# Small constant bf16 matmuls ahead of each sum of five edge sweeps and of the second attention pass of a graph network

**Profiler page.** How to read it: one execution, slowest core, us unless ns; L and a number is a source line. 1 busy time by engine, 2 the same in 40 slices (tenths; PEclk the granted TensorE clock), 3 DMA queues, 4 the chain that set the end, 5 groups by cost and what they waited for, 6 DMA issues and landing times.

```text
span 9031.7 us, 112686 instructions
## 1 busy us (share of the span) xinstructions
PE 7215.9 (80%) x23913; PEld 4080.5 (45%) x23913; DVE 5475.8 (61%) x20533; ACT 2698.1 (30%) x8799; POOL 5984.9 (66%) x6282
## 2 busy tenths in 40 slices
PE   8937888798888878888788774888868888788881
PEld 5524555444444434444333332555533333566661
DVE  7836666543444444444444445666668888777778
ACT  4721111121111101111000000222257777566661
POOL 5777777401777767777677764777747777777660
PEclk9968988799999989999766666999989999787775
DMA  1003333434555555555433343333430000333332
GB/s 50 3 19 97 105 106 106 87 122 140 148 159 158 157 121 158 157 158 158 105 105 105 105 96 106 105 105 105 101 37 3 3 3 3 89 101 99 98 98 43
DMA packets 484011, 862.56 MB, mean 96 GB/s; under 512 B 136119, under 2 KB 322332, under 8 KB 483230
## 3 DMA queue, kind: packets, MB, share of 16 engines
q0 software_dynamic: 280352, 659.02, 29.0%
q10 hardware_dynamic: 112912, 109.31, 3.7%
q1 hardware_dynamic: 90094, 87.02, 3.0%
HBM read 678.72 MB, written 176.19 MB: 95 GB/s over the span
## 4 chain that ended last, share of the span: by engine, by line
PE 54%; DMA 14%; issue 12%; POOL 10%; DVE 8%; ACT 2%; DVEq 0%; SPq 0%; ACTq 0%; POOLq 0%
PE ps L915 18%; DMA g<-rel_d,edges 10%; PE ps L1236 7%; PE ps L1251 7%; POOL g L608 6%; PE ps L1126 4%; PE ps L1093 4%; POOL slots_d L594 4%; PE ps L1263 2%; DMA g<-rows_d,edges 2%; PE ps L1237 2%; DVE AY L1534 2%; PE ps L1257 2%; DMA g<-src_logit_d,edges 1%; PE ps L1216 1%
## 5 line engine op out<-in xcount | busy, mean ns | idle before, releaser
L608 POOL DMA_INDIRECT g<-rel_d,edges x2496 | 2363.3, 947 | 1318.8 <-DMA rel_d<-g 491.5
L1534 DVE TENSOR_TENSOR AY<-AY,ps 128x256 f32 (+1 forms) x4160 | 1752.6, 421 | 2362.0 <-PE ps L915 2338.8
L915 PE MATMUL ps<-g,rows 128*128 128x256 f32 (+1 forms) x4160 | 1501.1, 465 | 562.6 <-DVE oh L1517 177.5
L915 PE MATMUL ps<-g,oh 128*128 128x256 f32 (+1 forms) x4160 | 1506.1, 470 | 351.6 <-issue 128.5
L915 PEld LDWEIGHTS ps<-g,rows 128*128 128x128 f32 x4160 | 769.0, 215 | 1299.2 <-DVE oh L1517 558.2
L915 PEld LDWEIGHTS ps<-g,oh 128*128 128x128 f32 x4160 | 804.5, 221 | 958.4 <-issue 449.1
L608 POOL DMA_INDIRECT g<-att_d,edges x832 | 810.5, 974 | 340.4 <-PE ps L1251 221.7
L608 POOL DMA_INDIRECT g<-rows_d,edges x832 | 796.1, 957 | 358.3 <-issue 138.0
L608 POOL DMA_INDIRECT g<-src_logit_d,edges x832 | 794.1, 954 | 341.5 <-issue 174.0
L1236 PE MATMUL ps<-AY,ones 128*128 128x512 f32 x1664 | 883.8, 614 | 149.1 <-ACT AY L850 111.1
L608 POOL DMA_INDIRECT g<-in_x,edges x832 | 788.7, 948 | 282.7 <-PE ps L915 163.2
(11 more groups left out here) (336 smaller groups left out, 9996.4 us busy)
## 6 DMA issues: line engine op xcount, KB each, us to landing
rel_d<-wt ACTq DMA_DIRECT2D x392, 256.0 KB, 2.5
rel_d<-g SPq DMA_DIRECT2D x49, 1024.0 KB, 4.4
g<-rel_d,edges POOLq DMA_INDIRECT x2496, 2.8
g<-in_x,edges POOLq DMA_INDIRECT x832, 2.8
g<-rows_d,edges POOLq DMA_INDIRECT x832, 2.8
g<-src_logit_d,edges POOLq DMA_INDIRECT x832, 2.4
g<-att_d,edges POOLq DMA_INDIRECT x832, 2.8
slots_d<-AY,g POOLq DMA_INDIRECT x441, 2.1
```

Of the source, the lines that this page charges most:

```text
L608: pool.indirect_dma_start(out=g[:, j, 0:width], out_offset=None, in_=table, in_offset=bass.IndirectOffsetOnAxis(ap=edges[:, word, c:c + 1] ...
L915: pe.matmul(sum_slot(order, j), one_hot_at(j % OHS), g[:, j, 0:width], start=True, stop=True).then_inc(s_mm, 1)
L1534: dve.tensor_tensor(tile_at(A, t, width), tile_at(A, t, width), sum_slot(order, j), ALU.add)\
```

**Old kernel.**

- time, median of 3 (us): 9020.36 (9018.48 to 9022.09)
- profiled execution, time / span (us): 9033.52 / 9031.7
- granted TensorE clock, mean of the span: 0.865 of full speed
- TensorE matmuls busy: 7215.9 us (80%), 23913 records
- GpSimd busy: 5984.9 us (66%), 6282 instructions
- VectorE busy: 5475.8 us (61%)
- ScalarE busy: 2698.1 us (30%)
- chain that ended last, by engine: PE 54%, DMA 14%, issue 12%, POOL 10%, DVE 8%, ACT 2%

**Task.**

```python
# L0: one sweep          agg = segment_sum(h[src], dst);  gelu(agg @ wr.T + br + h @ wroot.T) @ w2.T ...
# L1: three sweeps       xr = einsum('nd,rde->rne', x, W_rel[l]);  agg = segment_sum(xr[edge_type, src], dst)
#                        x = relu(agg + x @ W_root[l] + bias[l])
# L2: one sweep          red = segment_sum(h[src] + relvectors[edge_rel], dst);  gru_cell(red, h, ...)
# L3: two passes         e = leaky_relu(a_src[src] + a_dst[dst]);  m = segment_max(e, dst)
#                        ex = exp(e - m[dst]);  denom = segment_sum(ex, dst)
#                        out = segment_sum(h[src] * (ex / denom[dst]), dst)
# after each layer: x = layernorm(x + layer(x))
```

**Change tried.** Ahead of every sum TensorE now runs two to four matmuls (3, 2, 2, 4, 2 for the sweeps of order 0 to 4, and 4 for the second pass) of a constant 128x128 bf16 weight by a constant 128x256 bf16 operand, both read from the tile `ones`. They write into the part of PSUM that the sum writes next, and the sum overwrites them. The wait for a free part of PSUM moves ahead of them, and the waits for the rows and the one-hot matrix stay behind them.

```diff
+WARM = (3, 2, 2, 4, 2, 4)
...
+            warm_w = ones[:, :].bitcast(BF16)
+
+            def keep_warm(o, times):
+
+                for _ in range(times):
+                    pe.matmul(o, warm_w[:, 0:P], warm_w, start=True, stop=True)
+
             def sum_chunk(order, width, i, j):
                 c = NCH * order + U * i + j
-                pe.wait_ge(s_oh, c + 1)
-                pe.wait_ge(s_g[j], 16 * (CI * order + i + 1))
                 if not order:
                     pe.wait_ge(s_add, U + c - BANKS + 1)
                 elif j % 2 == 0:
                     pe.wait_ge(s_add, U + c - SLOTS + 2)
+                keep_warm(sum_slot(order, j)[:, 0:D], WARM[order])
+                pe.wait_ge(s_oh, c + 1)
+                pe.wait_ge(s_g[j], 16 * (CI * order + i + 1))
                 pe.matmul(sum_slot(order, j), one_hot_at(j % OHS), g[:, j, 0:width],
                           start=True, stop=True).then_inc(s_mm, 1)
...
                     if due(k, 9):
                         c, j, r = U * i + k - 9, (k - 9) % U, (k - 9) % RING2
+                        pe.wait_ge(s_add3, U + c - BANKS + 1)
+                        keep_warm(ps[:, j % BANKS, 0:D], WARM[5])
                         pe.wait_ge(s_wr, c + 1)
                         pe.wait_ge(s_wr_act, c + 1)
-                        pe.wait_ge(s_add3, U + c - BANKS + 1)
                         pe.matmul(ps[:, j % BANKS, 0:W3], ohb[:, j, :], wrow[:, r, :], start=True, stop=True)\
                             .then_inc(s_mm3, 1)
```

**Outcome.** New time over old: 1.0065, so slower.

The changed kernel took 9080.99 us (9064.71 to 9088.48, 8 runs) against 9022.16 us of the kernel before in the same session: a ratio of 1.0065, with a 95% interval of 1.0054 to 1.0076.

A forecast was written before the change was run, and what follows sets the result against it. The prediction took the gathers to bound the sweeps, and TensorE with its falling clock the second pass. It summed 9020 - 90 (second pass) + 35 (orders 1, 2 and 4) = 8965 us, range 8895 to 9060.

The forecast's parts named there:

- a gain of 90 us in the second attention pass: Second pass: 1.39 - 1.27 us over 832 chunks wins 100 us, counted as 90 for waits on other engines.
- 35 us lost in the sweeps: Orders 1, 2 and 4: added matmuls could cost perhaps 40, 40 and 60 us; counted as 35 us for the three together.
- the clock and the still time: Second pass: TensorE no longer idles, the clock stays at full speed, and a chunk takes 0.78 + 0.49 = 1.27 us.
- The price of a matmul: Added matmuls of 256 columns: about 0.12 us each, from 0.19 us for 392 columns; four add 0.49 us a chunk.
- The sweeps: Gathers set the pace at about 1.25 us each, whatever the clock; orders 0 and 3 stay as they are.
- the prediction had 1.33: Order 4: two more matmuls raise TensorE's busy time from 1.09 to 1.33 us a chunk, above the gathers' 1.26.
- The slower way that was named: Orders 1, 2 and 4 turn to TensorE's pace, losing 140 us against 90 won: about 9070 us; chance of slower 0.26.

**Why the prediction was wrong.**

The prediction was 8965 us, a gain of 90 us in the second attention pass less 35 us lost in the sweeps; the kernel became 59 us slower.

**Main cause.** In the second pass the four added matmuls per chunk cost TensorE more time than the better clock gave back. TensorE works there in trips of 16 chunks, and at the head of each it stands still for 3 to 3.6 us while 16 bucket numbers are loaded into registers. Before, a chunk at full clock mostly took 0.95 us, VectorE's pace, so that 16 chunks and the still time came to about 18.8 us (an estimate, 16 x 0.95 + 3.6); after, TensorE took 1.125 us a chunk, and 16 x 1.125 + 3.2 = 21.2 us. That is 2.4 us more, and over the 19.9 us that GpSimd needs for 16 gathers. The rest of a trip, mostly chunks at half clock, fell from 3.2 us (22.0, which is 1144 / 52, less 18.8) to 1.8 us (23.0, which is 1196 / 52, less 21.2): 1.4 us given back. The difference, 1.0 us in each of 52 trips, is the 52 us by which the pass grew. Three runs show where the loss lies. With the matmuls of the second pass alone taken out the kernel took 9015.9 us, the time of before. With two matmuls per chunk in place of four it took 8956.5 us, 0.73% less than before, and the pass 1076 us. With four, but without the register load (every chunk then uses bucket 0), the pass took 1059 us and the kernel 8946.4 us.

**What the added matmuls give and cost.** Without them the second pass had a mean clock of 0.77 to 0.86 in stretches of 200 us; with two of them 0.91 to 0.92, with four 0.90 to 0.93. So the first two bought all the clock that matmuls at this place bought. Nor did they lengthen a chunk at full clock: most chunks took 0.95 us with none and with two, because TensorE had been waiting for VectorE. With four a chunk took 1.125 us. Two shortened the pass from 1144 us (1122 us in another execution without them) to 1076 us; the other two lengthened it by 120 us.

**The step that failed: the clock and the still time.** The prediction set 1.27 us a chunk at full clock against the 1.39 us measured before, "if the clock stays at full speed, as I expect of an engine that no longer idles". The pass took 1.44 us a chunk (1196 / 832). TensorE does idle, by an instruction of its own queue: the added matmuls stand behind it and cannot fill its time. That is 3.2 / 16 = 0.20 us a chunk, and 1.8 / 16 = 0.11 us of half clock besides. Both terms were missing. The first could be read in the trace of the kernel before, where TensorE's waits ahead of the pass's sums were put down to "issue", waiting for nothing that the profile shows (total us, times, longest):

```profile
PE ps L1251 <- issue: 185.0, 55, 3.6
```

The kernel has a register load at the head of each trip of 16 chunks. Adding only that term to the predicted chunk, 1.27 + 0.20 = 1.47 us, would have given a slower kernel.

**The price of a matmul** was set too high, at 0.12 us, from matmuls of 392 columns in another stage. Four were to lengthen TensorE's chunk at full clock by 0.49 us, and lengthened it by 1.125 - 0.78 = 0.345 us, or by 0.175 us against the 0.95 us of most chunks. The slip was on the harmless side: with the true price and no still time, the pass would have gone at the gathers' pace, as it did with the load taken out.

**The sweeps** were read rightly as going at the gathers' pace, about 1.25 us a chunk at any clock. The 35 us counted for the sweeps that mix sums and dense products did not come: with the sweeps' matmuls alone the kernel took 9015.9 us, a ratio of 0.9997 (0.9988 to 1.0007). In the sweep of the recurrent layer TensorE's busy time went from 172.76 to 195.20 us of 200, at 159 chunks both times. That is 1.23 us a chunk where the prediction had 1.33, again by the price of a matmul, and under the gathers' 1.26.

**The slower way that was named**, about 9070 us, came near in time by chance and had the wrong place: it lost in the sweeps and won in the second pass.

**The loss at half clock.** The Trainium skill, page "TensorE: Matmul & The Clock Gate", section "HAM oscillation — how this bites in real kernels", tells of a loop in which a wait in every tile lets the clock fall each time, and counts the loss as half of the throttled time. The trace agrees on the loss: at a mean clock of 0.91 (7800 to 8700 us) 18% of the time, 4.1 of 23.0 us, is at half rate, so 2.1 us would be lost, where 23.0 - 21.2 = 1.8 us is left over. It differs in that the clock did not fall each time: 14 of 50 trips stayed at full clock through a still time of 3 us.

**Not settled.** TensorE's and VectorE's register loads were taken out together; which of the two alone would hold the pass was not tried. Nor was a load that starts at another place of the table (see the last section).

**What to carry to other kernels.**

Work that keeps TensorE's clock up is free only up to the time that the other engines leave: add up TensorE's own time for one round at full clock, still times included, and compare it with the round of the pacing engine (here 21.2 us with four matmuls and 18.7 with two, against the gathers' 19.9). Add no more of it than moves the granted clock; here the third and fourth matmul cost 120 us and left it where it was. An idle time that the profile puts down to "issue" and that recurs once per trip is worth looking up at the head of the trip: without that load, all chunks using bucket 0, the kernel took 74 us less than the kernel before, with the added matmuls or without them.

**What the runs showed of the hardware that was not expected.**

- In the second pass a load of 16 register values from on-chip memory took 3.80 us on TensorE and 3.61 us on VectorE, 0.24 and 0.23 us a value, and no matmul of TensorE behind it started meanwhile. The Trainium skill, page "Runtime: NRT & Kernel Launch", section "Instruction fetch mechanics", gives about 200 ns per register for such loads; its case reads other memory. That is no fixed price here: in the sweeps VectorE loads 16 values of the same table in a median of 1.10 us, 0.07 us a value (the line at the end). By the kernel's text the sweeps' loads start at a multiple of 16 values and those of the second pass 2 values (TensorE) or 10 (VectorE) before one; the first load of TensorE in that pass starts at the table's head and took 1.35 us for 14 values. Whether the start makes the difference was not tried.
- A better clock can be worth nothing. One sweep went from a clock of 0.62 to 1.00 and gathered 161 and 160 chunks in 200 us. With the register load taken out the second pass took 1059 us at a clock of 1.00 and 1060 us at 0.87.

VectorE's loads in the five sweeps of the kernel after (min/median/max ns, first and last start in us):

```profile
L433 DVEq TENSOR_LOAD <-bucket_of x260: 1095/1103/3516, 690.6 to 6526.6; - x130
```
